# Attention and mixture-of-experts layer on 8 cores: another load order, a wider q, half as many scatter DMAs

## The edit

The four row tiles of x are loaded first, each with a semaphore of its own; the last 192 rows become two tiles of 96 in one DMA. The loads of `wq` and `wkv` move from ScalarE's queue to SyncE's, behind x; the first expert load waits until the third row tile has landed. GpSimd computes the first tiles' rstd ahead of the masks. q of both groups lies side by side, so one operation handles 512 columns and 12 DMAs of 128 KB (two of them issued by ScalarE) take the place of 24 of 64 KB; its bias comes from a matmul of two rows. k of the second chunk is one unit of both groups. The step lists are new: among others 37 steps F stand in the place of 46, `PV` 6 and 7 come after M 10, and `MT` 7, `ST` 7 around M 0 and M 1.

```diff
-ROW_TILES = (P, P, P, P, P // 2)
+ROW_TILES = (P, P, P, 96, 96)
-LN1_GROUPS = ((0, 1), (1, 3), (3, 5))
+LN1_GROUPS = ((0, 1), (1, 2), (2, 3), (3, 5))
+KV_UNITS = ((0, 0, 1), (0, 1, 2), (1, 0, 2))
...
 SP_ORDER = [
-    ("QL", 0), ("QL", 1), ("QL", 2), ("QL", 3), ("QL", 4), ("QL", 5), ("QL", 6), ("QL", 7), ("QL", 8), ("ML", 0), ("QL", 9), ("QL", 10), ("ML", 1),
-    ("ML", 2), ("QL", 11), ("ML", 3), ("ML", 4), ("ML", 5), ("ML", 6), ("ML", 7),
+    ("QL", 0), ("QL", 1), ("QL", 2), ("QL", 5), ("QL", 6), ("QL", 7), ("QL", 8), ("QL", 9), ("QL", 10), ("ML", 0), ("QL", 11), ("ML", 1), ("ML", 2),
+    ("ML", 3), ("ML", 4), ("ML", 5), ("ML", 6), ("ML", 7),
...
 POOL_ORDER = [
-    ("UP", 0), ("LP", 0), ("LP", 1), ("LP", 2), ("E", 1), ("V2", 0), ("V2", 1), ("E", 3), ("E", 5), ("PL", 0), ("PL", 1), ("PL", 2), ("PL", 3),
+    ("LP", 0), ("LP", 1), ("LP", 2), ("UP", 0), ("LP", 3), ("E", 1), ("E", 3), ("V2", 0), ("V2", 1), ("E", 5), ("E", 7), ("PL", 0), ("PL", 1),
...
 ACT_ORDER = [
-    ("EL", 0), ("EL", 1), ("WOL", 0), ("EL", 2), ("EL", 3), ("RH", 0), ("RW", 0), ("TC", 0), ("Q", 0), ("E", 0), ("Q2", 0), ("VR", 0), ("E", 1),
+    ("RH", 0), ("EL", 0), ("WOL", 0), ("EL", 1), ("EL", 2), ("EL", 3), ("RW", 0), ("TC", 0), ("E", 0), ("E", 1), ("VR", 0), ("KV", 0), ("E", 2),
+    ("Q", 0), ("E", 3), ("KV", 1), ("Q2", 0), ("TC", 1), ("QL", 3), ("QL", 4), ("VT", 0), ("K2", 0), ("V2", 0), ("KV", 2), ("K2", 1), ("K2", 2),
+    ("Q", 1), ("VR", 1), ("EL", 4), ("EL", 5), ("VT", 1), ("Q2", 1), ("EL", 6), ("V2", 1), ("MT", 0), ("E", 4), ("E", 5), ("EL", 7), ("XRL", 0),
...
 DVE_ORDER = [
-    ("LA", 0), ("LA", 1), ("LA", 2), ("LX", 0), ("LA", 3), ("LX", 1), ("LX", 2), ("LA", 4), ("TC", 0), ("RL", 0), ("LX", 3), ("LX", 4), ("Q", 0),
+    ("LA", 0), ("LA", 1), ("LA", 2), ("LX", 0), ("RL", 0), ("LX", 1), ("LX", 2), ("LA", 3), ("TC", 0), ("LA", 4), ("UP", 0), ("RW", 0), ("E", 0),
+    ("LX", 3), ("LX", 4), ("KV", 0), ("E", 2), ("Q", 0), ("KV", 1), ("TC", 1), ("Q2", 0), ("VT", 0), ("K2", 0), ("KV", 2), ("K2", 1), ("K2", 2),
...
 PE_ORDER = [
+    ("F", 13), ("T", 1), ("T", 2), ("F", 14), ("F", 15), ("F", 16), ("KV", 0), ("Q", 0), ("KV", 1), ("VT", 0), ("T", 3), ("T", 4), ("KV", 2),
+    ("Q", 1), ("S", 0), ("F", 17), ("VT", 1), ("F", 18), ("F", 19), ("SF", 0), ("S", 1), ("MT", 0), ("F", 20), ("F", 21), ("F", 22), ("F", 23),
...
+        def q_slot(queue, k):
+            c, s = k // NP, k % NP
+            part = PRODUCTS[s][0]
+            queue.wait_ge(q_done[part], c + 1)
+            queue.dma_start(qst[s:ROWS:NP, c].rearrange("d h g t -> d h (g t)"), qp[:, part, c].rearrange("p g t -> p (g t)")).then_inc(q_in[c], 16)
...
         def _(sp):
-            sp.dma_start(xh[:, 0:2, :], x_in[0:2 * P, :].rearrange("(t p) d -> p t d", p=P)).then_inc(x_loaded[0], 16)
-            sp.dma_start(xh[:, 2, :], x_in[2 * P:3 * P, :]).then_inc(x_loaded[1], 16)
-            sp.dma_start(xh[:, 3, :], x_in[3 * P:4 * P, :]).then_inc(x_loaded[2], 16)
-            sp.dma_start(xh[0:HALO - 4 * P, 4, :], x_in[4 * P:HALO, :]).then_inc(x_loaded[2], 16)
+            for r in range(3):
+                sp.dma_start(xh[:, r, :], x_in[r * P:(r + 1) * P, :]).then_inc(x_loaded[r], 16)
+            sp.dma_start(xh[0:96, 3:5, :], x_in[3 * P:HALO, :].rearrange("(t p) d -> p t d", p=96)).then_inc(x_loaded[3], 16)
+            sp.dma_start(wq[:, :], wq_in[:, :]).then_inc(wq_loaded, 16)
+            sp.dma_start(wkv[:, :, :].rearrange("p c n -> p (c n)"), wkv_in[:, :]).then_inc(wkv_loaded, 16)
...
         def _(act):
             act.dma_start(rows_raw, rows_in.broadcast_to([2, B_ALL])).then_inc(rows_loaded, 16)
-            act.dma_start(wq[:, :], wq_in[:, :]).then_inc(wq_loaded, 16)
-            act.dma_start(wkv[:, :, :].rearrange("p c n -> p (c n)"), wkv_in[:, :]).then_inc(wkv_loaded, 16)
...
                 if kind == "EL":
+                    if k == 0:
+                        act.wait_ge(x_loaded[2], 16)
...
                 if kind == "Q":
+                    for g in range(GROUPS):
+                        dst = q_bank(k)[:, g * QCOLS:(g + 1) * QCOLS]
+                        for kc in range(KC):
+                            nc.tensor.matmul(dst, wq[:, kc * DIM + g * P:kc * DIM + (g + 1) * P], xT[:, kc, cols], start=(kc == 0), stop=False)
+                        last = nc.tensor.matmul(dst, rows_hl[:, B_Q + g * P:B_Q + (g + 1) * P], valid[:, cols], start=False, stop=True)
...
                 if kind == "S":
-                    pe.wait_ge(k_ready, u + 1)
-                    pe.wait_ge(q_in[u], 16 * NP)
+                    pe.wait_ge(k_ready, len(KV_UNITS) if t >= 2 else g + 1)
+                    pe.wait_ge(q_in[t // 2], 16 * NP)
```

More of the change, by code:

```diff
@@ L43 @@
 ROWS = NP * HD
-Q_SLOTS = [[s for s, pair in enumerate(PRODUCTS) if pair[0] == part] for part in range(PARTS)]
 MAXPARTS = 2
@@ L68 @@
 LOW_COLS = 768
-W_BQ = KC * DIM
-W_OFF = W_BQ + GROUPS
+W_OFF = KC * DIM
 W_QALL = W_OFF + PARTS - 1
-B_O = KV_COLS
+B_Q = KV_COLS
+B_O = B_Q + DIM
 B_R = B_O + DIM
@@ L171, in build @@
         wo = sb("wo", [P, 2, DIM], F32)
-        rows_raw = sb("rows_raw", [2, B_ALL], F32)
-        rows_h = sb("rows_h", [2, B_ALL], F32R)
+        valid = sb("valid", [2, HALO], F32R)
         rows_hl = sb("rows_hl", [2, B_VALID], F32R)
@@ L195, in build @@
         xT = sb("xT", [P, KC, HALO], F32)
-        qp = sb("qp", [P, PARTS, GROUPS, BLOCK], BF16)
-        rq = sb("rq", [P, GROUPS, BLOCK], F32)
+        qp = sb("qp", [P, PARTS, 2, GROUPS, QCOLS], BF16)
+        rq = sb("rq", [P, 2, GROUPS * QCOLS], F32)
         kp = sb("kp", [ROWS, 2, GROUPS, HALO], BF16)
@@ L201, in build @@
         rv = sb("rv", [P, SUBS * GROUPS, HD], F32)
-        qst = sb("qst", [ROWS + MAXPARTS, HEADS, BLOCK], BF16)
+        qst = sb("qst", [ROWS + MAXPARTS, 2, PER_GROUP, GROUPS, QCOLS], BF16)
         kst = sb("kst", [ROWS + MAXPARTS, GROUPS, HALO], BF16)
@@ L221, in build @@
         x2_h, x2_l = sb("x2_h", [P, KC, BLOCK], F32R), sb("x2_l", [P, KC, BLOCK], F32R)
+        rows_raw = prob2[0:2, :, :].rearrange("p a n -> p (a n)")[:, 0:B_ALL]
+        rows_h = x2_l[0:2, :, :].rearrange("p c n -> p (c n)")[:, 0:B_VALID]
         lg = sb("lg", [P, EXPERTS + 8], F32)
@@ L237, in build @@
         y = rk[:, 0:TILES * DIM].rearrange("p (t d) -> p t d", d=DIM)
-        x_loaded = [sem(f"x_loaded{n}") for n in range(3)]
+        x_loaded = [sem(f"x_loaded{n}") for n in range(4)]
         wq_loaded, wkv_loaded, wo_loaded, rows_loaded, xr_loaded = sem("wq_loaded"), sem("wkv_loaded"), sem("wo_loaded"), sem("rows_loaded"), sem("xr_loaded")
@@ L252, in build @@
         q_done = [sem(f"q{p}_done") for p in range(PARTS)]
-        q_in = [sem(f"q_in{g}") for g in range(2 * GROUPS)]
+        q_in = [sem(f"q_in{c}") for c in range(2)]
         kv_full, k_first, k_rest, k_second, k_ready, vT_ready = sem("kv_full"), sem("k_first"), sem("k_rest"), sem("k_second"), sem("k_ready"), sem("vT_ready")
@@ L265, in build, with q_bank, k_of @@
         passed_dve = sem("passed_dve")
-        def q_bank(g):
-            return st_ps[:, g, 0:QCOLS]
+        def q_bank(c):
+            return st_ps[:, c, :]
         def kv_bank(k):
-            return e_ps[:, 1 - k % GROUPS, 0:CHUNK_LEN[k // GROUPS]]
+            c, lo, hi = KV_UNITS[k]
+            return e_ps[:, lo:hi, 0:CHUNK_LEN[c]]
+        def k_of(t, k):
+            c, lo, hi = KV_UNITS[k]
+            return t[:, lo:hi, CHUNK_COLS[c]]
         def x_bank(kc):
@@ L290, in free, with qp_of, q_at @@
             return misc_free[USE[tag][0]]
-        def rk_of(g):
-            return rk[0:ROWS, g * HALO:(g + 1) * HALO]
+        rk3 = rk[0:ROWS, :].rearrange("p (g n) -> p g n", g=GROUPS)
         def chunks(t):
             return t.rearrange("p (c n) -> p c n", c=KC)
[L298 to L302, removed]
+        def qp_of(part, c):
+            return qp[:, part, c].rearrange("p g t -> p (g t)")
+        def q_at(at, n):
+            return at // QCOLS, slice(at % QCOLS, at % QCOLS + n)
         def e_bank(k, q):
@@ L320, in _ @@
                 if kind == "QL":
-                    u, part = k // PARTS, k % PARTS
-                    c, g = u // GROUPS, u % GROUPS
-                    sp.wait_ge(q_done[part], u + 1)
-                    for s in Q_SLOTS[part]:
-                        sp.dma_start(qst[s:ROWS:NP, g * PER_GROUP:(g + 1) * PER_GROUP, toks(c)], qp[:, part, g, toks(c)]).then_inc(q_in[u], 16)
+                    q_slot(sp, k)
                 if kind == "ML":
@@ L329, in _ @@
                     t, g = k // GROUPS, k % GROUPS
+                    c, own = q_at(t * P, P)
                     for part in range(MAXPARTS):
-                        sp.dma_start(qst[ROWS + part:ROWS + part + 1, g * PER_GROUP:(g + 1) * PER_GROUP, t * P:(t + 1) * P],
-                                     mp[part:MAXPARTS * PER_GROUP:MAXPARTS, k % 2, :]).then_inc(m_in[k % 2], 16)
```

(117 more changed lines are left out.)

## What the kernel has to compute

```python
# x: (4, 1024, 256); 16 heads of 16, 2 kv heads, window 64; 16 experts, top 6
def attn(x):                                    # x is already layernormed
    q, k, v = x @ Wq + bq, x @ Wk + bk, x @ Wv + bv
    k_win, v_win = windows_of_64(k), windows_of_64(v)      # centred on the token
    probs = softmax(einsum('bgrsd,bgswd->bgrsw', q, k_win))
    return einsum('bgrsw,bgswd->bgrsd', probs, v_win).reshape(b, s, 256) @ Wo + bo
def moe(x):
    gate = normalised_top6(softmax(x @ router_w.T + router_b))
    return sum(x @ expert_w[e] * gate[:, e] for e in range(16))
x = x + attn(layernorm(x))
x = x + moe(layernorm(x))
```

## Where the time went without the edit

| | |
|---|---|
| median of 3 runs | 129.44 us (128.35 to 129.83) |
| the profiled execution, its own time | 129.54 us |
| its span on the slowest core (core 2) | 127.7 us (cores 120.3 to 127.7) |
| busy, of that span | PE 84%, PEld 59%, DVE 67%, ACT 43%, POOL 42% |
| mean granted TensorE clock, core 2 | 0.918 of full speed |
| moved by DMA | 8.37 MB in 7054 packets |

### Profiler output for the unedited kernel

One profiled execution on the slowest core, in us unless ns is written; L12 is line 12 of the kernel. 1 busy time (PEld: TensorE's weight loads), 2 busy tenths in 40 slices (PEclk: granted clock), 3 DMA queues, 4 the chain that ended last, 5 costly groups with the idle time before them and its releaser, 6 DMA issues. The chain is left out here.

```text
span 127.7 us, 2336 instructions; the slowest of 8 cores (120.3 to 127.7 us)
## 1 busy us (share of the span) xinstructions
PE 107.1 (84%) x824; PEld 74.9 (59%) x824; DVE 85.6 (67%) x216; ACT 54.8 (43%) x111; POOL 53.9 (42%) x66
## 2 busy tenths in 40 slices
PE   3982999874939968898689999898999999899990
PEld 2752745644514435555366777576787888676770
DVE  4414755772946579999989989997837515950272
ACT  0350158665408485677765775204430263024300
POOL 6730203105123255555848568940553244504550
PEclk9997569999595589999986999999999999999999
DMA  3999513589930505000000000001000100010001
GB/s 95 223 265 308 201 41 103 99 141 330 198 63 7 175 15 164 6 6 2 0 0 0 5 0 3 3 0 41 0 5 0 41 0 0 0 41 0 0 0 41
DMA packets 7054, 8.37 MB, mean 66 GB/s; under 512 B 962, under 2 KB 5634, under 8 KB 7044
## 3 DMA queue, kind: packets, MB, share of 16 engines
q10 hardware_dynamic: 2116, 5.52, 15.4%
q1 hardware_dynamic: 4928, 2.72, 9.1%
HBM read 6.11 MB, written 0.52 MB: 52 GB/s over the span
## 5 line engine op out<-in xcount | busy, mean ns | idle before, releaser
L886 PE MATMUL e_ps<-we_h,x_h 128*128 128x512 f32 x62 | 26.2, 423 | 1.9 <-DVE xn L717 1.0
L886 PE MATMUL e_ps<-we_h,x_l 128*128 128x512 f32 x62 | 24.8, 400 | 0.0
L886 PE MATMUL e_ps<-we_l,x_h 128*128 128x512 f32 x62 | 24.7, 398 | 0.0
L388 POOL TENSOR_TENSOR prob_l<-prob,prob_h 128x768 f16<-128x768 f32 x8 | 13.9, 1739 | 13.3 <-ACT prob_h L485 13.3
L514 ACT ACTIVATE rq<-e_ps,gate 128x256 f32<-128x256 f32 x28 | 11.9, 470 | 10.4 <-PE e_ps L886 7.2
L717 DVE SCALAR_TENSOR_TENSOR xn<-e_ps,gate,xn 128x256 f32<-128x256 f32 x24 | 11.6, 482 | 6.0 <-PE e_ps L886 5.2
L384 POOL TENSOR_TENSOR we_l<-we_raw,we_h 128x512 fp32r<-128x512 f32 x8 | 10.5, 1311 | 12.0 <-ACT we_h L467 12.0
L886 PEld LDWEIGHTS e_ps<-we_h,x_h 128*128 128x128 f32 x62 | 11.8, 190 | 6.1 <-DVE xn L717 1.1
L404 POOL TENSOR_TENSOR vT<-vT,rq 128x512 f32<-128x512 f32 x8 | 10.3, 1291 | 8.4 <-ACT rq L514 8.4
L886 PEld LDWEIGHTS e_ps<-we_h,x_l 128*128 128x128 f32 x62 | 11.8, 191 | 2.7
L886 PEld LDWEIGHTS e_ps<-we_l,x_h 128*128 128x128 f32 x62 | 11.8, 191 | 1.9
(11 more groups left out here) (130 smaller groups left out, 203.2 us busy)
## 6 DMA issues: line engine op xcount, KB each, us to landing
we_raw<-ew ACTq DMA_DIRECT2D x8, 512.0 KB, 8.8
qst<-qp SPq DMA_DIRECT2D x24, 64.0 KB, 2.8
x<-x_in ACTq DMA_DIRECT2D x1, 512.0 KB, 3.9
out<-rk SPq DMA_DIRECT2D x4, 128.0 KB, 1.7
wq<-wq_in ACTq DMA_DIRECT2D x1, 258.0 KB, 4.2
xh<-x_in SPq DMA_DIRECT2D x1, 256.0 KB, 3.0
xh<-x_in SPq DMA_DIRECT2D x2, 128.0 KB, 5.2
wkv<-wkv_in ACTq DMA_DIRECT2D x1, 256.0 KB, 6.7
```

What stands on the lines that cost most here:

```text
L388: nc.gpsimd.tensor_tensor(prob_l2[:, k % 2, 0:LOW_COLS], prob2[:, k % 2, 0:LOW_COLS], prob_h2[:, k % 2, 0:LOW_COLS], ALU.subtract).then_in ...
L886: last = nc.tensor.matmul(e_ps[:, k % 2, :], x[:, c, rows], w[:, 2 * g:2 * g + 2, c, :], start=(n == 0), stop=(n == len(parts) - 1))
```

## Measured

Run time went up by 1.1%.

The change made the kernel about 1% slower: 130.13 us median (128.16 to 137.11, 20 runs) against 128.44 us (127.31 to 129.83, 20 runs), ratio 1.0107 with a 95% interval of 1.0063 to 1.0151. The medians are over all executions, while the ratios with an interval leave out those in which the cores of one die ran longer at a lower clock. The profiled execution took 129.52 us; its slowest core, core 3, has a span of 127.8 us, the others 122.2 to 126.2 us. The profiled execution of the kernel before took 129.54 us, so this pair of traces shows why nothing was gained, and not the loss of 1%. That loss sits on the slowest core: in the executions that the ratios compare, its span is 127.9 us at a clock of 0.907 in the median (9 executions), against 125.8 us at 0.945 in the kernel before (13 executions, measured beside the experiments), while the median core has 124.5 and 124.2 us.

What follows compares the result with a forecast made beforehand. The prediction saw transfers bound the kernel until about 45 us, then VectorE, and TensorE from 90 us. It summed 129.4 - 7.5 (first ST sooner) + 1 (costs) to about 123 us, range 119.0 to 127.0.

Steps and rivals of the forecast that it cites:

- With x ahead of the weights, the transposed chunk comes 3 us sooner: VectorE's x statistics: a 4.11 us wait on a late load goes; 4 us sooner, 1 us perhaps taken back.
- Half as many issues of q free 7 us of queue: SyncE's queue, held 13.71 us by 18 issues of q: half as many save about 9 x 0.76 = 7 us.
- The second S follows the first: Second S, before at 30.38 us: can directly follow the first, which needs both groups and gains little beyond 3 us.
- The first ST 7.5 us sooner: First ST, before at 37.40 us: 3 us from x plus 4 to 5 us from the queue of q.
- VectorE and TensorE can take the head start: Full engines after 45 us: VectorE, with 4.6 idle us between 35 and 45 us, can take most of 7.5 us.
- Two products with v behind M 10, bias matmuls, denser loads: 1 us against it: Cost side: PV 6 and 7 behind M 10, bias matmuls and denser loads together cost 1 us.
- The low clock between 35 and 45 us shortens: Granted clock of 0.67 between 35 and 45 us: this low stretch should shorten; no size given.
- The rival: loads pile up, 130.5 us: Expert-weight splits and later loads pile up ahead of M 0: 130.5 us; no own chance, within 1% 0.07, slower 0.05.
- The other half of the rival: Fewer F steps leave TensorE at a lower clock: 130.5 us; no own chance, within 1% 0.07, slower 0.05.

Runs made afterwards that it cites:

- the five kernels with the new lists: The changed kernel (130.1 us) and its variants: two loads put back (127.6), first maximum ahead of q's second half (129.8), both edits (128.0), loads spread (124.2).
- the three with the old lists: The kernel before (128.4 us), the same with its last expert load and second x load moved up (130.8), and with four loads spread (129.6).

## Afterwards

### Why the prediction was wrong

The forecast was 123.0 us (119 to 127) with 0.88 on faster; 130.1 us came, 1% slower. S are the steps that compute scores for the maximum, ST those that compute them again with the maximum, which small DMAs (2 KB each) bring in; M are the expert steps. **The main cause is that the change also moves 1 MB of loads up, so that 2.5 MB of expert weights and x are issued between 24.2 and 28.3 us, just ahead of the small DMAs of the first maximum, on which the engines then wait: 8.61 us of idle TensorE on the slowest core, 5.7 to 8.8 us on all eight.** With the last two loads put back where they had been, and nothing else, the kernel took 127.6 us; with all but one of the five issued one by one later, 124.2 us; and the kernel before with only those two loads moved up took 130.8 us instead of 128.3 us.

- *With x ahead of the weights, the transposed chunk comes 3 us sooner.* Right. Its copies started at 10.33 us instead of 13.21 us. q itself gained 1.3 us (12.93 instead of 14.25 us), because k of the first chunk goes ahead of it, and the first S, to which the forecast carried all 3 us, gained 0.7 us (24.13 instead of 24.80 us).
- *Half as many issues of q free 7 us of queue.* This term was mis-sized: 9 DMAs held the queue for 13.36 us where 18 had held it for 13.71 us, because it then waits for the second half of q. Nor was there so much to win: before, the maximum was ready at 28.53 us and issued at 30.45 us, so the queue held it for 1.9 us. It was issued 0.65 us sooner on the slowest cores, 2.4 us at the median of eight.
- *The second S follows the first.* Right: the second S started 2.5 us after the first (24.13 and 26.58 us) where it took 5.6 us before (24.80 and 30.38 us).
- *The first ST 7.5 us sooner.* **This step failed.** It started at 40.03 us instead of 37.40 us on the slowest cores, and 1.0 us later at the median of eight. The step counted what the queues spend on issuing and took the landing of the small transfers as following by itself, although in the kernel before the first ST already waited 2.02 us on them, in a stretch where the DMA engines were 97% busy. From the end of their issue to the first ST 8.7 us passed instead of 5.5 us (median of eight: 8.4 instead of 5.3 us). The step did not price the bytes: the new list of ScalarE, in the diff, has the last expert load and the second load of x ahead of the first ST instead of far behind it. 3.3 MB moved between 28 and 40 us where 2.1 MB had; at about 330 GB/s the surplus is 3.8 us, an estimate near the 3.3 us by which the landing got later.
- *VectorE and TensorE can take the head start.* Right. In the changed kernel the first expert matmul starts at 58.7 to 63.9 us (median 60.0; before 62.6), with the loads spread at 53.9 to 58.6 us (median 55.6), and that kernel takes 124.2 us. That this is within 1.2 us of the forecast is in part luck: its first ST came 3.9 us sooner than before and not 7.5 us, and the 7 us at the first expert matmul came by the fifth S, of which the forecast had no term.
- *Two products with v behind M 10, bias matmuls, denser loads: 1 us against it.* Somewhat more. From the first to the last expert matmul 58.1 us pass instead of 56.5 us on the slowest cores, which uses up the 1.6 us by which the stage starts sooner there; every core of the five kernels with the new lists took 57.6 to 59.1 us, every core of the three with the old lists 56.3 to 56.8 us. That the deferred steps are the reason is read from the orders, and was not tried.
- *The low clock between 35 and 45 us shortens.* Wrong in the changed kernel: it was 0.50 there instead of 0.67, the lower of the two levels (1.2 GHz), after TensorE had stood idle for 8.61 us, and over the eight cores 0.50 to 0.72 instead of 0.67 to 1.00. With the loads spread it was 0.65 to 1.00. So it goes with the stall and is most likely part of its price; how much was not measured.
- *The rival: loads pile up, 130.5 us.* Its time was nearly right, its place was not: the pile was not the expert weights waiting to be split ahead of M 0, but their loads in front of a 2 KB transfer. The other half of the rival, that 37 steps of filler matmuls in place of 46 leave TensorE at a lower clock, was not tried; the kernel with the loads spread has the same 37 and took 124.2 us, so they do not explain the lost gain. All outcomes but a gain of over 1% had 0.12 together, and the two moved entries would have justified more.

What the profile would have told: the first ST already waited for the small DMAs, in a stretch where the DMA row of the page before reads 9 (0.97 between 28 and 36 us). The Trainium skill, page "DMA: Bandwidth & Descriptors", section "Rules for kernel authors", states that spreading DMAs over issuing engines does not help bandwidth, since they all run on the same 16 DMA engines and interleave. The runs agree: with no q transfer of the second half ahead of them in their own queue, the small DMAs still took 5.3 to 8.3 us from the end of their issue to the first ST while the other queue's loads ran, and with the loads issued later, and those q transfers ahead again, 1.8 to 4.0 us. The same section of the Trainium skill advises to issue a DMA early and wait for it late; here, moving only two loads up in the kernel before cost 2.5 us.

What stays open: why the kernel before got slower (ratio 1.0119) with its loads spread although its first ST came 2.4 us sooner at the median; why the changed kernel lost 1% and not only its gain, since its profiled execution took no longer than that of the kernel before and the loss sits on a slowest core with a lower clock (0.907 instead of 0.945); and what moving the first maximum ahead of q is worth by itself, since with the loads early it gained nothing (129.8 us) and beside late loads the clock differed.

### What to carry to other kernels

Before moving a bulk load up into a gap, look for the small transfer that comes next and on which a whole chain waits: the bytes in flight ahead of it, on any queue, delay it by about their own transfer time. Here taking 1 MB and 2 MB away, 3 and 6 us at the 330 GB/s of that stretch, shortened its way from 8.4 to 5.8 and to 2.1 us at the median. Count those bytes, not issue slots, and look at the busy share as well: the rate itself varied from 179 to 332 GB/s with the engines full. When a large reordering yields nothing, look for a stretch with all engines idle and the DMA row full; there, moving two list entries gave back 2.5 us, and moving four gave 5.9 us. And look for the next step with the same need before taking one wait away: the maximum ahead of q only moved the wait to the fifth S.

### What the hardware showed that was not expected

With the five loads on the other queue beside them and the second half of q behind them, the 2 KB DMAs of the maximum within the SBUF took 5.3 to 8.3 us from the end of their issue to the first ST (median of eight cores 7.1 us). With four of the five loads issued later it was 1.8 to 4.0 us (median 2.1 us), although the second half of q was then ahead of them in their queue; these are upper bounds, as some cores did not wait there. The Trainium skill, page "DMA: Bandwidth & Descriptors", section "Queues, rings and completion order", says that an engine takes turns between its queues in packets, and that the write to the semaphore lands only after all earlier writes of that engine, across its queues; the second statement would fit the delay, but no run here separates the two.

In the changed kernel with the loads spread, the slowest core lost its time early, at a low clock, and not on a transfer. Its windows (core 2):

```profile
16.00:18.00 2.00, 1.20 (x11) 0.69 (x9) 1.26 (x3) 1.41 (x4) 1.26 (x1) 1.00 0.44 122
18.00:20.00 2.00, 1.67 (x7) 1.34 (x8) 1.21 (x4) 0.89 (x3) 0.00 (x0) 0.86 0.77 202
20.00:22.00 2.00, 2.00 (x7) 1.21 (x6) 0.44 (x2) 0.64 (x3) 0.53 (x1) 0.50 0.35 102
...
24.00:32.00 8.00, 8.00 (x88) 4.75 (x89) 3.40 (x8) 2.99 (x8) 0.54 (x1) 0.50 0.55 142
```

The clock fell to the lower level at about 19.5 us, after an idle of 1.14 us for the copy of the second chunk, and stayed there through 8 us in which TensorE was busy without a gap. The first S began at 26.39 us there, against 23.07 us on core 4, whose clock stayed full although its TensorE was as busy between 16 and 20 us (2.86 us there, 2.87 us on core 2): why the clock fell on one and not on the other stays open. In the kernel before, every core had a clock of 0.96 to 1.00 between 20 and 28 us; most of them had paid between 8 and 20 us instead (core 2: 0.72 there).
